# Attention logits as 32-row fp32 products instead of three split products per bank, in an eight-core language-model tower

### What does this kernel compute?

```python
h = _L0_tok_ref(x, ...)                       # embedding and 4 layers
x = _layernorm(h)
Q, K, V = heads(Wq), heads(Wk), heads(Wv)      # (B, H, T, dim)
scale = jnp.clip(jnp.exp(logit_temp), 0.01, 20.0)
projK = jnp.einsum('bhtd,dp->bhtp', K, planes_T).reshape(Bx, H, Tx, l_tables, k_bits)
logitsK = jnp.einsum('bhtlk,kr->bhtlr', jnp.tanh(projK) / scale, protos_T)
probsK = jax.nn.softmax(logitsK, axis=-1).reshape(Bx, H, Tx, s)
bucket_K = jnp.einsum('bhts,bhtd->bhsd', probsK, K)
bucket_V = jnp.einsum('bhts,bhtd->bhsd', probsK, V)
scores = jnp.einsum('bhtd,bhsd->bhts', Q, bucket_K) / jnp.sqrt(jnp.float32(dim))
attn = jax.nn.softmax(scores, axis=-1)
out = jnp.einsum('bhts,bhsd->bhtd', attn, bucket_V)
h = h + (out @ Wo.T + bo)
h = h + _L0_ffn_ref(_layernorm(h), ...)
```

### Which lines change?

The tanh of the projected keys is kept in fp32, in one tile, where it was written twice (fp32 and fp32r) and its low part computed on GpSimd; the corner table is no longer split either. The logits are made by 16 fp32 products, one for each head, each on its own 32 rows of the tanh and of the table. The order of the heads is changed: product (c, j) takes rows of head group j and writes columns of chunk c into bank j, so that four products in a row use four row tiles and four banks. All four banks are complete with the last round, c = 3. Before the first product TensorE now waits for all four banks to be free and for both halves of the tanh. The buckets read the probabilities in the new order and wait for all four parts.

```diff
--- before.py
+++ after.py
@@ -115,7 +115,6 @@
         wk_rows = sb("wk_rows", [P, KC, D])
         planes = sb("planes", [P, P // HD * W])
         protos = sb("protos", [P, HQ * S])
-        protos_h, protos_l = (uh_all[:, i].rearrange("p m t -> p (m t)")[:, 0:HQ * S] for i in range(2))
         wp_h, wp_l = sb("wp_h", [P, KC, HEADS * W], F32R), sb("wp_l", [P, KC, HEADS * W], F32R)
         scal = sb("scal", [P, 8])
         wq_h, wkv_h = (win_h[0][:, :, k * HEADS * W:(k + 1) * HEADS * W] for k in range(2))
@@ -129,8 +128,7 @@
         nt = sb("nt", [P, TS, D])
         nh = [win_l[1][:, i, KC * TS * T:2 * KC * TS * T].rearrange("p (k s t) -> p k s t", k=KC, s=TS) for i in range(2)]
         nl = [win_l[1][:, i, 0:KC * TS * T].rearrange("p (k s t) -> p k s t", k=KC, s=TS) for i in range(2)]
-        th_f = u_all[:, 2].rearrange("p m t -> p (m t)").rearrange("p (s c t) -> p s c t", s=TS, c=HC)
-        th_h, th_l = (win_h[1][:, i, :].rearrange("p (s c t) -> p s c t", s=TS, c=HC) for i in range(2))
+        th = u_all[:, 2].rearrange("p m t -> p (m t)").rearrange("p (s c t) -> p s c t", s=TS, c=HC)
         qp = emb[:].rearrange("p n d -> p (n d)").rearrange("p (a s c t) -> p a s c t", a=2, s=TS, c=HC)
         kv = win_raw[:].rearrange("p k (a w) -> p (k a) w", a=2)
         e = [gate_all[:].rearrange("p a m t -> p (a m t)").rearrange("p (c s) -> p c s", c=HC),
@@ -183,11 +181,9 @@
         zeroed, blocks = sem("zeroed"), sem("blocks")
         wp_done, wp_high, wp_low = sem("wp_done"), sem("wp_high"), sem("wp_low")
         temp_exp, scales, protos_full = sem("temp_exp"), sem("scales"), sem("protos_full")
-        protos_high, protos_low = sem("protos_high"), sem("protos_low")
         xt_gained, xt_ready, xt_bo = sem("xt_gained"), sem("xt_ready"), sem("xt_bo")
         stat_in, mv_in, var_in, rstd_in, n_in = (sem(f"{n}_in") for n in ("stat", "mv", "var", "rstd", "n"))
         n_turned, n_high, n_low = sem("n_turned"), sem("n_high"), sem("n_low")
-        th_low = sem("th_low")
         logits_in, lmax_in, shifted, e_in = sem("logits_in"), sem("lmax_in"), sem("shifted"), sem("e_in")
         lsum_in, lrec_in, p_in = sem("lsum_in"), sem("lrec_in"), sem("p_in")
         s_in, smax_in, es_in, srec_in = sem("s_in"), sem("smax_in"), sem("es_in"), sem("srec_in")
@@ -431,14 +427,6 @@
                         nc.gpsimd.tensor_tensor(e2[:, j], e2[:, j], srec[:, j, :].unsqueeze(2).broadcast_to([P, HC, S]),
                                                 ALU.mult).then_inc(share_in, 1)
 
-                    def rest_of_tanh(half):
-
-                        await_taken(pool, (f"p{half}", i + 1))
-                        c = slice(2 * half, 2 * half + 2)
-                        nc.gpsimd.tensor_tensor(th_l[:, :, c], th_f[:, :, c], th_h[:, :, c].bitcast(F32),
-                                                ALU.subtract).then_inc(th_low, 1)
-
-                    new_tables = i % 2 and live(i + 1)
                     if live(i):
 
                         for c in range(HC):
@@ -452,8 +440,6 @@
 
                         pool.wait_ge(res_in, i - 3)
                         nc.gpsimd.tensor_tensor(hb, h, bias[:], ALU.add).then_inc(hb_in, 1)
-                    if new_tables:
-                        rest_of_tanh(0), rest_of_tanh(1)
                     if live(i - 1):
                         share_scores(0), share_scores(1), share_scores(2)
                     if live(i - 1) and i < SEQS:
@@ -633,8 +619,7 @@
                             c = slice(2 * int(kind[1]), 2 * int(kind[1]) + 2)
                             if b:
                                 act.wait_ge(logits_in, HC * b)
-                            nc.scalar.activation(th_f[:, :, c], split, ACT.Tanh)
-                            last = nc.scalar.activation(th_h[:, :, c], split, ACT.Tanh)
+                            last = nc.scalar.activation(th[:, :, c], split, ACT.Tanh)
                         elif kind in ("q0", "q1"):
 
                             c = slice(2 * int(kind[1]), 2 * int(kind[1]) + 2)
@@ -773,8 +758,6 @@
                 nc.scalar.activation(scal[:, 3:4], scal[:, 0:1], ACT.Exp).then_inc(temp_exp, 1)
                 states_parts(STEPS - 1)
                 take_norm(0)
-                act.wait_ge(protos_full, 1)
-                nc.scalar.activation(protos_h, protos[:], ACT.Copy).then_inc(protos_high, 1)
                 y_high_part(STEPS - 1, 0)
                 attention_body(-1)
                 y_high_part(STEPS - 1, 1)
@@ -1187,9 +1170,6 @@
                 nc.vector.tensor_scalar(protos[:], protos[:], scal[:, 4:5], None, ALU.mult).then_inc(protos_full, 1)
                 norm_low(0)
                 y_sum(STEPS - 1, 0), y_sum(STEPS - 1, 1), y_sum(STEPS - 1, 2), y_gate(STEPS - 1, 0), y_sum(STEPS - 1, 3)
-                dve.wait_ge(protos_high, 1)
-                nc.vector.tensor_tensor(protos_l, protos[:], protos_h.bitcast(F32), ALU.subtract
-                                        ).then_inc(protos_low, 1)
                 y_gate(STEPS - 1, 1)
                 z_norm(STEPS - 2, 0)
                 z_norm(STEPS - 2, 1)
@@ -1419,13 +1399,13 @@
                         what = ("bucket", b)
                         await_free(pe, what)
                         await_taken(pe, ("kv", b))
+                        pe.wait_ge(p_in, HQ * b + HQ)
                         for c in range(HC):
-                            pe.wait_ge(p_in, HC * b + c + 1)
                             for j in range(HQ):
                                 hd = c * HQ + j
                                 last = nc.tensor.matmul(bank_of(what)[j * W:(j + 1) * W, c * S:(c + 1) * S],
                                                         kv[:, b % KVS, hd * W:(hd + 1) * W],
-                                                        e[b % 2][:, c, j * S:(j + 1) * S], start=True, stop=True)
+                                                        e[b % 2][:, j, c * S:(c + 1) * S], start=True, stop=True)
                         last.then_inc(filled[order[what][0]], 1)
 
                     def fp8_layer():
@@ -1452,23 +1432,25 @@
                     projections = next_fills(i)
                     if live(i):
 
-                        pe.wait_ge(protos_low, 1)
+                        pe.wait_ge(protos_full, 1)
+                        await_taken(pe, ("p0", i // TS * TS))
+                        await_taken(pe, ("p1", i // TS * TS))
+                        if i == 0:
+
+                            pe.wait_ge(scanned, STEPS)
+                            pe.wait_ge(y_full, PAIRS * STEPS)
+                            pe.wait_ge(z_normed, TS * (STEPS - 1))
+                        elif i == 1:
+                            pe.wait_ge(shifted, HQ)
+                        else:
+                            pe.wait_ge(es_in, HQ * (i - 1))
                         for c in range(HC):
-                            pe.wait_ge(th_low, 2 * (i // TS) + c // 2 + 1)
-                            if i == 0:
-
-                                if c == 0:
-                                    pe.wait_ge(scanned, STEPS)
-                                elif c < HC - 1:
-                                    pe.wait_ge(y_full, PAIRS * STEPS)
-                                else:
-                                    pe.wait_ge(z_normed, TS * (STEPS - 1))
-                            elif i == 1:
-                                pe.wait_ge(shifted, c + 1)
-                            else:
-                                pe.wait_ge(es_in, HQ * (i - 2) + c + 1)
-                            three(big[c][:], lambda k: th_h[:, i % TS, c, :], lambda k: th_l[:, i % TS, c, :],
-                                  lambda k: protos_h, lambda k: protos_l, 1).then_inc(logits_in, 1)
+                            for j in range(HQ):
+                                rows = slice(j * W, (j + 1) * W)
+                                last = nc.tensor.matmul(big[j][:, c * S:(c + 1) * S], th[rows, i % TS, c, :],
+                                                        protos[rows, j * S:(j + 1) * S], start=True, stop=True)
+                                if c == HC - 1:
+                                    last.then_inc(logits_in, 1)
                     if i == 0:
                         residual(STEPS - 1)
                         layer_out(STEPS - 1)
```

### What does the profiler show before the change?

One profiled execution on the slowest core, in us unless ns is written; L12 is line 12 of the kernel. 1 busy time (PEld: TensorE's weight loads), 2 busy tenths in 40 slices (PEclk: granted clock), 3 DMA queues, 4 the chain that ended last, 5 costly groups with the idle time before them and its releaser, 6 DMA issues.

```text
span 380.9 us, 8454 instructions; the slowest of 8 cores (377.9 to 380.9 us)
## 1 busy us (share of the span) xinstructions
PE 333.5 (88%) x2968; PEld 308.4 (81%) x2968; DVE 325.5 (85%) x755; ACT 273.6 (72%) x690; POOL 261.0 (69%) x233
## 2 busy tenths in 40 slices
PE   0489899999999999999994999999898979997782
PEld 0379799999999999999994997777777767875671
DVE  0488889999989999999997899699989998989764
ACT  2487977779878788887763554896868686967940
POOL 6433887688887798687796594956595757657521
PEclk9999899999999999999999798999999999999987
DMA  6933042110121111101000000000000000000000
GB/s 122 265 90 98 15 99 71 29 57 23 34 71 31 55 57 35 49 3 55 2 3 0 0 2 3 1 3 2 3 0 15 2 16 1 15 12 5 16 15 28
DMA packets 8474, 13.35 MB, mean 35 GB/s; under 512 B 2032, under 2 KB 4208, under 8 KB 8432
## 3 DMA queue, kind: packets, MB, share of 16 engines
q1 hardware_dynamic: 8048, 11.76, 11.1%
q0 software_dynamic: 384, 1.05, 1.0%
HBM read 11.75 MB, written 1.05 MB: 34 GB/s over the span
## 4 chain that ended last, share of the span: by engine, by line
PE 47%; DVE 34%; issue 6%; ACT 5%; POOL 5%; DMA 3%; DVEq 0%; POOLq 0%
PE bank L1218 25%; PE bank L1279 11%; DVE lmax L933 4%; DVE lsum L949 4%; PE bank L1234 4%; DVE nmx L960 3%; DVE u_all L941 2%; DVE gate_all L941 2%; ACT x_res L670 2%; POOL emb L354 2%; PE bank L1250 2%; PE bank L1252 2%; DMA emb<-in_tok_emb,idx 2%; DVE qv L997 2%; DVE nt L920 2%
## 5 line engine op out<-in xcount | busy, mean ns | idle before, releaser
L861 DVE SCALAR_TENSOR_TENSOR u_all<-bank,par,u_all 128x254 f32<-128x254 f32 (+2 forms) x192 | 77.0, 464 | 1.7 <-ACT u_all L558 1.5
L1218 PE MATMUL bank<-xh,win_h 128*128 128x256 f32 x256 | 54.4, 295 | 1.4 <-ACT xh L511 1.4
L1218 PE MATMUL bank<-xl,win_h 128*128 128x256 f32 x256 | 52.7, 288 | 0.0
L1218 PE MATMUL bank<-xh,win_l 128*128 128x256 f32 x256 | 52.7, 288 | 0.0
L670 ACT ACTIVATE x_res<-bank,nmx 128x128 f32<-128x128 f32 x128 | 45.8, 397 | 5.5 <-DVE nmx L960 5.4
L367 POOL TENSOR_TENSOR ul_all<-u_all,uh_all 128x512 fp32r<-128x512 f32 x32 | 41.4, 1295 | 8.2 <-ACT u_all L577 8.2
L373 POOL TENSOR_TENSOR yl<-u_all,yh 128x512 fp32r<-128x512 f32 x32 | 41.1, 1297 | 4.4 <-ACT yh L519 4.3
L1218 PEld LDWEIGHTS bank<-xh,win_h 128*128 128x128 f32 x256 | 41.2, 198 | 1.9 <-issue 1.8
L1218 PEld LDWEIGHTS bank<-xh,win_l 128*128 128x128 f32 x256 | 41.1, 197 | 0.0
L1218 PEld LDWEIGHTS bank<-xl,win_h 128*128 128x128 f32 x256 | 41.0, 197 | 0.0
L431 POOL TENSOR_TENSOR x_res<-x_res,srec 128x512 f32<-128x512 f32 x31 | 32.4, 1059 | 12.3 <-DVE srec L965 12.3
(11 more groups left out here) (161 smaller groups left out, 1047.1 us busy)
## 6 DMA issues: line engine op xcount, KB each, us to landing
win_raw<-in_win SPq DMA_DIRECT2D x8, 512.0 KB, 5.7
wo_raw<-in_wo SPq DMA_DIRECT2D x4, 512.0 KB, 3.8
wc_raw<-in_wc SPq DMA_DIRECT2D x8, 128.0 KB, 2.8
out<-zn SPq DMA_DIRECT2D x8, 128.0 KB, 1.7
wb_raw<-in_wb SPq DMA_DIRECT2D x4, 128.0 KB, 4.9
protos<-in_protos SPq DMA_DIRECT2D x32, 0.2 KB
win_raw<-in_wq SPq DMA_DIRECT2D x1, 512.0 KB, 4.1
win_raw<-in_wkv SPq DMA_DIRECT2D x1, 512.0 KB, 4.3
```

The costliest lines, as they stand in the source:

```text
L861: nc.vector.scalar_tensor_tensor(dst[:, :, n:T], src[:, :, 0:T - n], par[:, k_par, 4 * m + 3 - n:4 * m + 4 - n], dst[:, :, n:T], ALU.mult, ...
L1218: last = nc.tensor.matmul(outp, l(k), r(k), start=(n == 0), stop=(n == 3 * chunks - 1))
```

### How fast was the old version?

| | before |
|---|---|
| median of 3 executions | 382.67 us |
| all three | 386.21, 382.60, 382.67 us |
| span of the profiled execution, slowest core | 380.9 us (377.9 to 380.9 over the cores) |
| PE busy | 333.5 us (88%), 2968 instructions |
| PE weight loads busy | 308.4 us (81%) |
| DVE busy | 325.5 us (85%), 755 instructions |
| ACT busy | 273.6 us (72%), 690 instructions |
| POOL busy | 261.0 us (69%), 233 instructions |
| chain that ended last | PE 47%, DVE 34%, issue 6%, ACT 5%, POOL 5%, DMA 3% |

### Faster or slower?

Slower: a run takes 2.5% more time than it did.

The changed kernel takes 392.59 us (median; 392.42 to 393.79) against 382.63 us before: ratio 1.0248 with a 95% interval of 1.0202 to 1.0293. It is 10 us slower, and the forecast of 385.2 us, 381.8 to 389.2, missed it.

The account below looks back on a forecast made before the run. VectorE's chain was taken to bound the attention; the later maximum, less 0.5 us for shorter vector operations, adds 3 less 0.5 us in the fast case, 6 in the slow one: 385.2 us expected, range 381.8 to 389.2.

Parts of the forecast that it names:

- The stage and its limit: Attention: VectorE's per-sequence chain sets the pace, almost without idle time except 1.35 us ahead of the first row maximum.
- The pace of the new products: TensorE's logits: 32 instructions shrink from 2.90 us to 1.2 us if four row tiles overlap, 2.1 us if not.
- The slower case: TensorE's logits without real overlap of four row tiles: 2.1 us, maximum starting at about 320.2, 6 us in all.
- paces of 60 and 30 ns: Attention products on TensorE: scores about 60 ns apart, two row tiles at a time; bucket products about 30 ns, four.
- The price of the late start: Logits await all four banks: maximum 0.8 to 1.7 us later in three or four steps; 3 us fast, 6 slow.
- the four waits of before: VectorE's waits for logits ahead of the maxima, 5.1 us in all, in about four of seven steps between sequences.
- The strongest way to the other side: Attention: ScalarE and GpSimd relief brings last exponentials forward as much as logits wait; 381.5 us; within 1% given 0.53.
- The 0.5 us that the forecast took off: VectorE in attention: less overlap with GpSimd may shorten the vector operations behind it, say 0.5 us in all.
- the forecast's 0.2 to 1.2 us at the first sequence: First sequence of the attention: the maximum starts 0.2 to 1.2 us later because the logits await all four banks.

### Why was the prediction wrong?

**The main cause** of the 10 us is a set of two waits and, on top of them, TensorE's clock. Put into the old kernel with nothing else, the two waits, all four banks free ahead of the logits and all four parts of the probabilities ahead of the buckets, took it from 382.5 to 388.5 us. The other 4 us came with TensorE's missing work: the changed kernel's granted clock was 0.94 against 0.975, and when 64 useless products of 512 columns were put behind its logits the clock came back to 0.97 and the time fell from 392.6 to 389.5 us.

**The stage and its limit: right.** The forecast said that VectorE's chain sets the pace of the attention and that its one gap is ahead of the first maximum. With only the logits' wait changed, in the kernel before, 0.8 to 1.0 us came on four of the steps between sequences, and nothing on the steps where VectorE had other work to do, such as the one from the first maximum of sequence 4 to that of sequence 5, 19.7 us in both kernels.

**The pace of the new products: right.** Two cases were left open, 1.2 us if four row tiles overlap and 2.1 us if not. The trace shows 32 instructions in 1.17 us, against 1.16 us for 16 instructions of the scores, which use two row tiles at a time. The slower case was put too high: with the same logits products made two row tiles at a time, 32 instructions took 1.72 us. (Its paces of 60 and 30 ns are lower than its own division gives, 18.9 us by 256 being 74 ns and 4.7 by 128 being 37; the 1.2 us came out all the same.) This is what the Trainium skill says in "TensorEngine Tiling (Array Packing)", section "Key Properties": different tiles can load weights and multiply in parallel. The trace agrees.

**The price of the late start: right in kind, too small in sum.** The forecast was 0.8 us in three or four steps, about 3 us. It took the four waits of before to lie in four of the seven steps; one of them, 1.05 us, is ahead of the very first maximum, and three are in the steps. In the old kernel with this wait alone the idle time in these three grew by 0.8 us (1.35 to 2.15 us), and the first maximum of sequence 2, which had no wait before, got one of 0.9 us; with two steps that grew by 0.3 and 0.4 us the attention grew by 4.0 us, and 4.9 us were timed. "In the others the maximum starts without a wait" was read as safe; such a step has only as much slack as its VectorE work happens to give.

**The buckets' wait: left out of the sum.** The forecast described the order of the logits but gave no price to the other wait in the diff, which makes the buckets stand until the last of four probabilities is there. In most sequences it costs nothing, because the buckets run a whole body later. In the last one they follow the probabilities at once. With this wait alone the old kernel took 385.3 us, 3.0 more, and in its profile all of the growth of the attention, 2.1 us, lay behind the first maximum of the last sequence. Part of this is the clock: behind a gap of 2.91 us the last sequence's bucket products took 1.94 us in place of 1.08.

**TensorE's clock: left out altogether, and that was the step that put the time outside the range.** The forecast called TensorE's shorter logits a gain that merely might not reach the end. In the traces the clock has two levels, 1.2 and 2.4 GHz (granted clock 0.50 and 1.00). In the kernel before, TensorE was at the lower one for about 2 x 0.030 x 381 = 23 us of the slowest core's span, in the changed kernel for 2 x 0.061 x 391 = 48 us. The additional stretches lie in the attention, where TensorE had had work nearly all the time and now idled up to 1.7 us ahead of the logits, up to 1.9 us ahead of the scores, and 2.6 and 3.5 us ahead of two of the buckets. In the changed kernel's chain from 324 to 343 us TensorE's work is on the path at the lower clock (start us, us, what):

```profile
327.58 1.16 PE bank L1391 x16
328.74 1.53 PE bank L1374 x8
330.27 2.01 PE bank L1391 x16
332.28 1.04 PE bank L1374 x4
333.32 2.56 PE bank L1198 x12
```

Sixteen instructions of the scores (L1391) take 1.16 us at a granted clock of 1.00, behind 1.2 us in which TensorE stood idle; two lines on, sixteen more take 2.01 us at 0.50. The Trainium skill tells of this in "TensorE: Matmul & The Clock Gate", section "What's actually happening": a clock gate is set by how busy the engine has recently been. By that rule less work can lower the clock, and the traces agree: with two of three logits products taken out of the old kernel, all waits kept, the clock went from 0.975 to 0.95, and with the useless products added to the changed kernel from 0.94 to 0.97.

**How the parts add up.** They are not separate. Less work alone, two of three logits products left out of the old kernel, cost it only 1.3 us in the median (and about 5 in three of ten executions) at a clock of 0.95, nearly as low as after the change. That it cost so little is in part because the first bank was then ready sooner, which took the waits ahead of the maxima from 4.0 to 5.4 us over the cores to 1.4 to 3.3; that the old order also left TensorE more slack is likely but not shown. On top of the two waits the missing work cost 4.1 us. The two waits cost 4.9 and 3.0 us one by one and 6.0 together. So a split of the 10 us into three fixed shares is not to be had. Two statements are: 6 us for the waits with full work, 4 us for what the missing work and the new form of the products add to them. Of these 4, 3.1 came back with the useless products; but they also filled the gap ahead of the buckets, so a part of the 3.1 belongs to that wait: the stretch behind the last sequence's first maximum went from 45.5 to 44.2 us on the median core, below the 45.6 of the old kernel with both waits.

**The strongest way to the other side did not come.** The relief of ScalarE and GpSimd (10.6 us less busy on GpSimd) was said to bring the last exponentials forward by as much as the logits now wait for them, about 0.8 to 1 us. They came forward by 0.26 us: in the step from sequence 5 to 6, at full clock, the last exponential ended 17.75 us behind the step's start in the changed kernel and 18.01 in the old one. The maximum then started 1.41 us behind that end, where it had been 0.40 before, so the step grew from 18.4 to 19.2 us. In the steps at a low clock the last exponentials came later than before, by 0.7 us from sequence 3 to 4 and by 1.1 from 6 to 7. The 0.5 us that the forecast took off for shorter vector operations did not show either: the maxima and the subtractions behind them took 0.68 us each in both kernels.

**What stays open.** On the slowest core the first maximum came 1.4 us earlier in the changed kernel's profile, but the cores of one profile scatter there by about 3 us, and the median core has it at 217.3 us in both kernels; so the forecast's 0.2 to 1.2 us at the first sequence do not show. Why the first step is 0.5 to 0.6 us longer in every kernel with shorter logits (11.5 to 11.7 us on every core, 11.0 or 11.1 on most cores of the others) was not looked into. Nor was it tried to give back the buckets' parts in the changed kernel.

### What carries over to other kernels?

Cheaper products did not help here, where the next engine waited for their first result; look at when the first result is ready, not when the last is. Packing several outputs into one round of products means that the round starts with the last free output and all results end together: if the consumer takes them one by one, that trades a shorter TensorE time for a later first result, and two banks at a time, with the logits in 1.72 us in place of 1.17 and 2.90, made the changed kernel 5.7 us faster. Before taking work from TensorE in a stage where it also waits, look at its granted clock: the lost work may come back as stretches at half the clock, and the test is to put useless work back behind the critical product and see whether the kernel gets faster. And look at all eight cores of a profile: the slowest one can have a low-clock stretch that the others lack, as the old kernel with both waits had (169.9 us of attention on one core, 167.0 to 167.4 on seven).

### What did the runs show of the hardware?

- Adding TensorE work made a kernel faster: eight more products of 512 columns in each of eight sequences, 2.11 us each time, took 3.1 us off (392.6 to 389.5 us), with the clock up from 0.94 to 0.97.
- Four row tiles of fp32 products with 32 rows ran 32 instructions in 1.17 us at full clock. With two row tiles at a time the same logits products took 1.72 us for 32, and the scores, of the same shape, 1.16 us for 16. So four tiles were 1.5 times as fast for the same products; why the scores are slower than the logits with two tiles is open.
- One gap of 2.91 us ahead of the last buckets, where there had been gaps of 1.17 and 0.64 us, was followed by 32 instructions in 1.94 us at a granted clock of 0.50, in place of 1.08.
- With two of three logits products left out and nothing else changed, ten executions of one kernel took 382.7 to 387.9 us; in the one profiled, one core lost 3.8 us in a single step to the lower clock.
- With only the logits' start held back, by less than 1 us in each sequence, VectorE's idle time ahead of the maxima grew from 5.1 to 8.4 us, the attention by 4.0 us and the timed kernel by 4.9: nothing behind the wait took any of it back.
